# A two-layer graph network: z1 one turn further ahead, a seventh slot of R, and z2 transposed in 32-feature blocks

## The edit

Outside the load stage, in turns 1 and 12 to 38 (28 turns), z2 of node units takes the route of z1: ScalarE normalises all ten tiles (with Relu), VectorE stream-transposes each half, and TensorE multiplies blocks of 32 features by `W1S4`; the ten transposes on TensorE, the two drains of z2 and VectorE's share of the tiles go. The bias of `W1` moves into the activation that drains. The first layer of a unit is issued at the end of the turn before, its z1 half a turn and more earlier, and statistics are made for unit + 3. `R` has seven slots and loads go four turns ahead. The neighbour sum of the first chunk of a pair (`gathered`) is also issued at the end of the turn before. To pay for the memory, `beyond`, `hits` and `ea` share one buffer, and the turned z2 lies in part of `TD`. The loading of weights ahead of turn 0 is rearranged, with the block weights copied by VectorE.

```diff
-RING = 6
+RING = 7
+def by_blocks(turn):
+    return 1 <= turn < LAST + 1 and within(turn, LOAD) is None
@@ act_tiles
-    if turn < 1 or within(turn, LOAD) is not None or (within(turn, LAST + 1) is not None and turn + 1 < PAIRS):
+    if turn < 1 or within(turn, LOAD) is not None:
         return range(0)
-    return range(HALF, UNIT)
+    return range(0 if by_blocks(turn) else HALF, UNIT)
@@ SyncE
-                if turn + 3 < UNITS:
-                    load(turn + 3)
+                if turn + 4 < min(UNITS, PAIRS + RING):
+                    load(turn + 4)
@@ TensorE
+            def blocks(names, w, zt):
+                for j in range(H // 32):
+                    for i in range(4):
+                        rows, lo = slice(32 * i, 32 * i + 32), 512 * (i % 2)
+                        last = nc.tensor.matmul(F[names[i // 2]][0:H, lo:lo + COLS // 2], w[rows, j, :],
+                                                zt[rows, j].rearrange("p t r -> p (t r)"),
+                                                start=j == 0, stop=j == H // 32 - 1)
+                        if j == H // 32 - 1 and i % 2:
+                            last.then_inc(full[names[i // 2]], 1)
...
                 if l:
-                    gathered(0)
+                    gathered(turn, 1)
...
-                if second:
-                    pe.wait_ge(z2_dve, before + 1)
+                if second and by_blocks(turn):
+                    pe.wait_ge(z2t_full, turned(turn))
+                    claim("F2", turn, "w1")
+                    claim("F1", turn, "w1")
+                    blocks(("F2", "F1"), W1S4, z2t)
+                elif second:
+                    pe.wait_ge(z2_dve, dve_turns(turn))
                     claim("F2", turn, "z2")
                     transposes("F2", z2[:, 0:HALF, :])
...
+                if load is None and unit + 1 < PAIRS:
+                    first_layer(unit + 1)
                 if second:
-                    pe.wait_ge(done["F2"], nth("F2", turn, "w1"))
-                    claim("N0", turn, "second")
-                    tall("N0", ga, W2[:], H)
+                    last_layer(turn, 0)
                 if search is not None:
                     spread_src(turn, 2 * search + 1, 1)
+                if layer_of(turn + 1)[0]:
+                    gathered(turn + 1, 0)
+                if load is not None and unit + 1 < PAIRS:
+                    first_layer(unit + 1)
                 if second:
-                    pe.wait_ge(done["F1"], nth("F1", turn, "w1"))
-                    claim("N1", turn, "second")
-                    tall("N1", gb, W2[:], H)
+                    last_layer(turn, 1)
@@ ScalarE
                 if turn + 1 < PAIRS:
-                    tiles = [("z1", k) for k in range(UNIT)] + tiles
+                    tiles[0:0] = [("z1", k) for k in range(HALF, HALF + 2)]
+                    tiles += [("z1", k) for k in range(HALF + 2, UNIT)]
...
-                if second:
+                if second and not by_blocks(turn):
                     drain("F2", turn, "z2", ga[:], K1)
                     drain("F1", turn, "z2", gb[:], K1)
...
+                if by_blocks(turn):
+                    drain_w1("F1", 1, turn)
+                    drain_w1("F2", 0, turn)
...
+                if turn + 2 < PAIRS:
+                    act.wait_ge(z1t_full, 2 * (turn + 1) + 1)
+                    normalise_first(turn + 2, (turn + 1) % 2, range(HALF))
@@ VectorE
+            def turn_z2(turn, half):
+                dve.wait_ge(z2_act, act_halves(turn - 1) + half + 1)
+                tiles = slice(half * HALF, (half + 1) * HALF)
+                nc.vector.transpose(z2t[:, :, tiles].rearrange("p j t r -> p t j r"),
+                                    z2[:, tiles, 0:H].rearrange("p t (j r) -> p t j r", r=32)).then_inc(z2t_full, 1)
...
+                if ahead < UNITS:
+                    dve.wait_ge(x_in[ahead % RING], 16 * (ahead // RING + 1))
+                    statistics(own_rows(ahead), UNIT)
+                if next_node:
+                    for name in ("F0", "F1"):
+                        dve.wait_ge(full[name], nth(name, turn, "h1"))
+                    turn_rows(unit + 1, 0)
...
+                if by_blocks(turn):
+                    turn_z2(turn, 0)
+                if l is not None:
+                    mean_rows(turn, l, 2 * pair)
+                if by_blocks(turn):
+                    turn_z2(turn, 1)
```

More of the change, by code:

```diff
@@ L111, in uses @@
     if second:
-        u["F2"] += ["z2", "w1"]
-        u["F1"] += ["z2", "w1"]
+        u["F2"] += ["w1"] if by_blocks(turn) else ["z2", "w1"]
+        u["F1"] += ["w1"] if by_blocks(turn) else ["z2", "w1"]
     if within(turn, SEARCH) is not None:
@@ L154, in act_tiles, with act_halves, dve_turns, turned @@
 def act_tiles(turn):
-    if turn < 1 or within(turn, LOAD) is not None or (within(turn, LAST + 1) is not None and turn + 1 < PAIRS):
+    if turn < 1 or within(turn, LOAD) is not None:
         return range(0)
-    return range(HALF, UNIT)
-def act_turns(turn):
-    return len([t for t in range(turn + 1) if act_tiles(t)])
+    return range(0 if by_blocks(turn) else HALF, UNIT)
+def act_halves(turn):
+    return sum(len(act_tiles(t)) // HALF for t in range(turn + 1))
+def dve_turns(turn):
+    return len([t for t in range(1, turn + 1) if len(act_tiles(t)) < UNIT])
+def turned(turn):
+    return 2 * len([t for t in range(turn + 1) if by_blocks(t)])
 def sides_normalised(turn):
@@ L261, in build @@
         z1t_full = sem("z1t_full")
+        z2t_full = sem("z2t_full")
         z2_act = sem("z2_act")
@@ L330, in _ @@
         def _(sp):
-            sp.dma_start(own_rows(0), unit_rows(x, 0)).then_inc(x_in[0], 16)
+            for unit in range(2):
+                sp.dma_start(own_rows(unit), unit_rows(x, unit)).then_inc(x_in[unit], 16)
             sp.wait_ge(consts_dve, 1)
@@ L339, in _ @@
                              v[cut + off:N_EDGES].rearrange("(t p) -> t p", t=1)).then_inc(loaded_rows, 16)
-            for unit in range(1, 3):
+            for unit in range(2, 4):
                 sp.dma_start(own_rows(unit), unit_rows(x, unit)).then_inc(x_in[unit], 16)
@@ L443, in _ @@
                         keep_gathered(n)
+                if PAIRS + RING <= turn + 4 < UNITS:
+                    load(turn + 4)
             for unit in range(UNITS - RING, UNITS):
@@ L653, in messages, with gathered, first_layer, last_layer @@
                 wide(name, WE[:], ea[:, u], H, zx[:, u * HALF:(u + 1) * HALF, 0:H])
+            def gathered(turn, u):
+                l, pair = layer_of(turn)
+                c = 2 * pair + u
+                pe.wait_ge(g_in[c % GB], 16 * HALF * ((l - 1) * CHUNKS // GB + c // GB + 1))
+                claim("F2", turn, f"a{u}")
+                wide("F2", WS[:], state[:, cols(c)], K1, G[:, c % GB])
+            def blocks(names, w, zt):
[7 more added lines that the diff above has]
+                            last.then_inc(full[names[i // 2]], 1)
+            def first_layer(unit):
+                pe.wait_ge(z1t_full, 2 * (unit + 1))
+                claim("F0", unit, "h1")
+                claim("F1", unit, "h1")
+                blocks(("F0", "F1"), W4, z1t)
+            def last_layer(turn, k):
+                name, g = (("F2", ga), ("F1", gb))[k]
+                pe.wait_ge(done[name], nth(name, turn, "w1"))
+                if by_blocks(turn) and k == 0:
+                    pe.wait_ge(done["F1"], nth("F1", turn, "w1"))
+                claim(f"N{k}", turn, "second")
+                tall(f"N{k}", g, W2[:], H)
+            pe.wait_ge(blocks_sb, 1)
+            first_layer(0)
+            pe.wait_ge(done["N0"], 1)
+            pe.wait_ge(loaded_b, 16 * 8)
+            pe.wait_ge(consts_dve, 4)
             for turn in range(TURNS):
@@ L680, in _ @@
                     key_rows(turn, 1)
[L681 to L693, removed]
+                if first and unit >= PAIRS:
                     pe.wait_ge(z1_full, 2 * (unit + 1))
@@ L711, in _ @@
                 if search is not None:
-                    key_rows(turn, 0)
-                if l:
-                    gathered(1)
+                    spread_src(turn, 2 * search, 0)
                 if first and unit < PAIRS:
@@ L722, in _ @@
                     layer("F1", hb, "h2", 1)
+                if search is not None:
+                    key_rows(turn, 0)
                 if l is not None:
@@ L745, in _ @@
                     tall("N1", hb, WS[:, 0:H], H)
-                if second:
+                if second and not by_blocks(turn):
                     if act_tiles(turn):
-                        pe.wait_ge(z2_act, act_turns(turn))
+                        pe.wait_ge(z2_act, act_halves(turn))
                     claim("F1", turn, "z2")
@@ L756, in _ @@
                     edge_rows(turn, mail, 1)
-                if second:
-                    w = W1S if before < PAIRS else W1
+                if by_blocks(turn):
+                    pass
```

(121 more changed lines are left out.)

64 lines of the change are left out of this document (27 added, 37 removed).

## What the kernel has to compute

```python
h = relu(layernorm(x))
for i in range(3):                                   # L0
    s = segment_sum(h[src], dst); deg = segment_sum(1, dst)
    h = h @ W_self.T + b + (s / maximum(deg, 1)[:, None]) @ W_neigh.T
    if i < 2: h = relu(h)
x = x + h
h = relu(layernorm(x))                               # L1
msg = relu(h[src] + edge_attr @ W_edge.T + b_edge)
g = (1 + eps) * h + segment_sum(msg, dst)
x = x + relu(g @ W1.T + b1) @ W2.T + b2
```

## Where the time went without the edit

| What | Value |
|---|---|
| Time before, median of 3 | 1060.77 us (1055.45 to 1061.08) |
| The profiled execution: time, span | 1057.02 us, 1055.2 us |
| Busy share of the span: PE, DVE, ACT, POOL | 90%, 78%, 62%, 62% |
| Granted TensorE clock, mean | 0.941 |
| Chain that ended last: PE, DVE, ACT, POOL, issue | 56%, 23%, 8%, 5%, 4% |
| Load stage, 150 to 200 us: PE, DVE, ACT, POOL busy | 46.50, 47.28, 36.67, 27.97 us |
| One tile normalised on ScalarE (L856), one drain of `gb` (L788) | 460 ns, 699 ns |

### One profiled run, no edit

One profiled execution on the slowest core, in us unless ns is written; L12 is line 12 of the kernel. 1 busy time (PEld: TensorE's weight loads), 2 busy tenths in 40 slices (PEclk: granted clock), 3 DMA queues, 4 the chain that ended last, 5 costly groups with the idle time before them and its releaser, 6 DMA issues.

```text
span 1055.2 us, 19835 instructions
## 1 busy us (share of the span) xinstructions
PE 954.8 (90%) x6590; PEld 728.6 (69%) x6590; DVE 823.1 (78%) x3062; ACT 656.2 (62%) x1359; POOL 649.4 (62%) x612
## 2 busy tenths in 40 slices
PE   2899999998989999999999999987899999978983
PEld 1677777776766777776777777755677777766762
DVE  5769999999776888887687878776488888967860
ACT  4556777667656767676667676756466656635750
POOL 0655554555475667677776566772344588877765
PEclk9689999999789999999899999998699999989995
DMA  4423433344234344444445343533355666346500
GB/s 131 118 83 118 139 108 105 97 125 132 82 105 155 110 122 115 126 112 136 125 130 146 96 129 92 142 109 118 113 150 167 162 172 158 90 126 170 135 29 27
DMA packets 131721, 126.81 MB, mean 120 GB/s; under 512 B 104911, under 2 KB 107937, under 8 KB 131523
## 3 DMA queue, kind: packets, MB, share of 16 engines
q1 hardware_dynamic: 111658, 96.46, 30.6%
q0 software_dynamic: 19136, 28.89, 11.4%
q10 hardware_dynamic: 826, 0.19, 0.1%
HBM read 76.68 MB, written 49.47 MB: 120 GB/s over the span
## 4 chain that ended last, share of the span: by engine, by line
PE 56%; DVE 23%; ACT 8%; POOL 5%; issue 4%; SPq 1%; DMA 1%; POOLq 0%; DVEq 0%
PE N L592 21%; PE F L575 15%; PE F L688 6%; DVE st L958 6%; PE F L569 5%; DVE S L1043 5%; PE F L586 4%; PE F L578 4%; POOL out L517 3%; DVE z L1130 3%; DVE hits L1021 2%; DVE R L1010 2%; POOL G L499 2%; ACT z L811 2%; ACT state L788 1%
## 5 line engine op out<-in xcount | busy, mean ns | idle before, releaser
L499 POOL DMA_INDIRECT G<-neigh_table,q_idx x300 | 315.0, 1050 | 192.3 <-issue 85.3
L484 POOL DMA_INDIRECT xg<-in_x,x_idx x200 | 216.6, 1083 | 166.6 <-ACT zx L856 83.4
L1010 DVE TENSOR_TENSOR R<-R,N 128x480 f32<-128x480 f32 x200 | 124.3, 642 | 73.3 <-PE N L592 73.3
L958 DVE BATCH_NORM_STATS2 st<-R 128x6 f32<-128x96 f32 x1000 | 164.6, 243 | 9.0 <-DMA R<-in_x 4.9
L811 ACT ACTIVATE z<-R,shift,rstd 128x96 f32<-128x96 f32 x400 | 157.1, 458 | 0.4 <-DVE shift L987 0.4
L819 ACT ACTIVATE h<-F,bias 96x640 f32<-96x640 f32 x80 | 58.8, 784 | 149.6 <-PE F L688 149.6
L517 POOL DMA_INDIRECT out<-R,end_idx x98 | 115.3, 1177 | 38.7 <-issue 28.6
L1043 DVE TENSOR_TENSOR_SCAN S<-same,S,state 97x640 f32<-97x640 bf16 x60 | 93.0, 1549 | 38.4 <-ACT state L788 37.4
L586 PE MATMUL F<-h,WS 97*97 97x512 f32 (+1 forms) x320 | 102.5, 449 | 17.5 <-ACT h L819 16.6
L788 ACT ACTIVATE gb<-F 97x640 f32<-97x640 f32 x100 | 69.9, 699 | 63.1 <-PE F L569 45.9
L569 PE MATMUL F<-ident,z 128*97 128x128 f32 x600 | 89.0, 285 | 12.1 <-ACT z L856 9.3
(11 more groups left out here) (139 smaller groups left out, 1837.2 us busy)
## 6 DMA issues: line engine op xcount, KB each, us to landing
R<-in_x SPq DMA_DIRECT2D x40, 480.0 KB, 5.1
out<-R SPq DMA_DIRECT2D x40, 480.0 KB, 2.8
neigh_table<-T SPq DMA_DIRECT2D x60, 240.0 KB, 2.5
TD<-neigh_table SPq DMA_DIRECT2D x60, 240.0 KB, 4.2
x_slots<-xg SPq DMA_DIRECT2D x20, 480.0 KB, 4.5
G<-neigh_table,q_idx POOLq DMA_INDIRECT x300, 2.6
R<-x_slots SPq DMA_DIRECT2D x10, 480.0 KB, 4.0
XS<-x_slots SPq DMA_DIRECT2D x20, 240.0 KB, 4.9
```

Of the source, the lines that this page charges most:

```text
L484: pool.indirect_dma_start(out=xg[:, u, k, :], out_offset=None, in_=x, in_offset=bass.IndirectOffsetOnAxis(ap=x_idx[:, n * UNIT + k:n * UNI ...
L499: pool.indirect_dma_start(out=G[:, c % GB, k, :], out_offset=None, in_=table[l], in_offset=bass.IndirectOffsetOnAxis(ap=q_idx[:, c * HALF ...
L958: last = nc.vector.bn_stats(st[:, col + k, :], rows[:, k, :])
```

## A guess before measuring

The prediction took TensorE to bound the layer turns: about 30 us gained there, none in the load stage, some 4 us from the start and early first layer, so 1061 - 34, about 1027 us, range 1005 to 1052.

## Measured

Slower: a run takes 8.5% more time than it did.

The changed kernel takes 1149.08 us (median of 4, 1146.25 to 1152.93) against 1059.9 us before: a ratio of means of 1.0852, with a 95% interval of 1.0807 to 1.0898. The profiled execution has a span of 1146.8 us, 91.6 us more than before, and a mean granted clock of 0.865 in place of 0.941. Some executions fall into a slower state, and ratios leave them out: four of the seven runs of the kernel before beside the first four experiments (1064.98 to 1069.66 us), and one of the thirteen beside the last.

The account below looks back on a forecast made before the run.

Parts of the forecast that it names:

- TensorE sets the pace of a layer turn: Layer turns: TensorE, busy 49.58 of 50 us, loses 1.46 us a turn, 41 us over 28 turns.
- VectorE's work stayed even: Layer turns: on VectorE 1.73 us of normalisations leave and 1.34 us of transposes come; its 14.4 us fit a 16.3 us turn.
- a quarter of the gain off for new waits: Layer turns: z2 now passes ScalarE and VectorE before TensorE, so a quarter of 41 us is deducted, leaving about 30 us.
- the chain there is TensorE almost without a gap: Layer turns of 17.8 us: the chain was said to run through TensorE with almost no gap.
- The load stage keeps its z2 route: Load stage: z2's route stays and VectorE is as busy as TensorE, so no gain was counted.
- The rearranged start and the early first layer: Start of the kernel and first layer issued early: together they may give some 4 us.
- The other side: Rival: idle stretches lower TensorE's clock; eight more turns lose about 6 us each, 48 us, giving about 1075 us; slower: chance 0.09.
- 30 were forecast: Layer turns, 28 in all: gain of about 30 us, after a quarter of 41 us is taken off for waits.

Follow-up runs that it names:

- the first four experiments: Changed kernel with, in the load stage alone, VectorE's scans first, TensorE's key products first, both, or 11 idle TensorE products added: 1106.93, 1095.69, 1079.56, 1127.66 us.
- the last: Changed kernel with both old orders back in the load stage and idle TensorE products before the scans in layers 2 and 3: 1054.18 us.

## Afterwards

### Why the prediction was wrong

The main cause of the slower kernel: in the load stage, where the route of z2 did not change, the new order of two engines leaves TensorE without work ahead of the scan, and TensorE then runs at half clock. VectorE makes statistics and a transpose of z1 (1.68 and 0.66 us) ahead of the scan, and TensorE issues the first layer (1.87 us) before the key products, for which VectorE's chain waits, instead of beside that chain. A load turn rose from 21.9 to 29.9 us (2.3 us more waiting, and the same work 5.6 us longer at a clock of 0.83 in place of 1.00), the stage by 70.3 of the 91.6 us. With both old orders back in this stage alone the kernel took 1079.6 instead of 1149.1 us, and the stage became 58.5 us shorter.

Point by point:

- **TensorE sets the pace of a layer turn, and loses 1.46 us in each of 28 turns.** The exchange itself was right: 1.80 us of block products came and the transposes and whole products went, and VectorE's work stayed even (14.5 and 14.3 us a turn). But a turn at full clock fell only from 17.8 to 17.4 us, and nine of the twenty turns of layers 2 and 3 were slow. Within a turn at full clock, TensorE's work fell from 17.56 to 16.57 us, 0.99 and not 1.46 us, as its other products took longer than before; and its waits rose from 0.21 to 0.87 us, 0.57 and 0.30 us of it for the two scans. I took a quarter of the gain off for new waits; three quarters of it went. The statement that the chain there is TensorE almost without a gap misread the chain. In every layer turn of the kernel before it also held these two rows, 2.3 of 17.8 us:

```profile
519.86 0.71 ACT state L788
...
520.59 1.56 DVE S L1043
```

So the way through ScalarE and VectorE was already as long as TensorE's own work beside it (TensorE waited 0.21 us at its end), and 49.58 busy of 50 us did not mean that the others had room. In the kernel after, VectorE's statistics, transpose and two scans stand in a row there (1.69, 0.58, 1.44 and 1.56 us), and with the TensorE products behind them they fill the whole turn.

- **"The load stage keeps its z2 route, so I count nothing for it."** This is the step that failed. The route stayed, but the diff moves the statistics, the transpose of z1 and the first layer in those turns too, and I had the row that should have warned me: VectorE was busy 47.28 and TensorE 46.50 of 50 us there, so neither had room for a new order that makes it wait for the other. Put back alone, VectorE's old order gave 1106.9 us and TensorE's 1095.7 us (one run each), so neither is the cause by itself; together they open the gap. With both back a load turn still takes 24.1 us: in the trace TensorE waits 1.65 us for the drain of the first layer. No run tested this remainder by itself.
- **The rearranged start and the early first layer give some 4 us.** The store of the first unit came 8.6 us later. In the trace ScalarE waits 10.7 us for the statistics of the third unit. On VectorE these stand behind 24 copies of block weights (two groups of 3.16 us) and behind 6.4 us in which VectorE itself waits for TensorE's set-up products, which come after the products of the first unit. No run tested this.
- **The other side: idle stretches bring the half clock, eight turns, 48 us, about 1075 us.** In the layer turns this was right: nine of them ran partly at half clock, at 3.1 us each and not 6, some 28 us. Most of the loss came another way, which this rival did not name: in the load stage TensorE had no less work, it had it in a worse order, and the price was 8 us a turn. So the chance of 0.09 was too low. Adding TensorE work that nothing reads showed what the half clock costs, twice. Eleven idle products in each load turn (2.6 us) made the changed kernel 21 us shorter. Four idle products in each turn of layers 2 and 3 took the kernel with the load orders put back from 1079.6 to 1054.2 us, with no turn over 18 us left among those that were slow.

With the load orders back and TensorE kept busy in layers 2 and 3, the stages of turns 12 to 34 take 401.1 us against 412.7 us before. That is some 12 us in 23 of the 28 turns, and the stretch behind them, with four more, takes 112.2 against 121.7 us, so these stages bring about 21 us where 30 were forecast; no run separates the new route from the other edits there. The load stage (233.9 against 222.2 us) and the start (67.9 against 59.1 us) take it back, and the kernel comes out level with the one before.

### What to carry to other kernels

Follow each moved instruction into every stage it runs in, not just the stage that the change is about: ask which other engine waits behind it there. Work taken off an engine that reads as 99% busy brings only what the next-longest chain leaves, and it can turn hidden slack into short stand-stills. Short stand-stills of the matmul engine can cost several times their length (0.87 us cost about 3 us more in nine turns of twenty here, and nothing more in the others), so look at the granted clock of each stage beside the busy shares.

### What was not expected of the hardware

Very short stand-stills were enough to bring TensorE to the lower of its two clock levels (1.2 and 2.4 GHz): filled with work, they left no slow turn in layers 2 and 3. Turns with the very same two stand-stills, 0.57 and 0.30 us, ran some at full clock (17.4 us) and some with a stretch at half clock (20.6 us): in the changed kernel eleven of one kind and nine of the other. What picks the turn was not found. The length of a stand-still alone does not decide it: with both old orders back in the load stage TensorE stood still for 1.65 us in every load turn, and the clock of 100 to 250 us was 0.99.

The Trainium skill, page "TensorE: Matmul & The Clock Gate", section "A second HAM failure mode: psum-queue depth-cycling", describes a kernel whose TensorE is idle for short moments between groups of matmuls often enough that the clock goes back and forth between two levels. This case's traces agree that short waits can do it: with the two stand-stills filled the slow turns vanished, 25 us in all.
